# A masked matmul, two layer norms and a 4-bit matmul on eight cores: the order of the first tiles' loads, mask sums and block turns

**Profile.** How to read it: one execution, slowest core, us unless ns; L and a number is a source line. 1 busy time by engine, 2 the same in 40 slices (tenths; PEclk the granted TensorE clock), 3 DMA queues, 4 the chain that set the end, 5 groups by cost and what they waited for, 6 DMA issues and landing times.

```text
span 971.7 us, 13082 instructions; the slowest of 8 cores (970.0 to 971.7 us)
## 1 busy us (share of the span) xinstructions
PE 906.4 (93%) x4148; PEld 409.4 (42%) x4148; DVE 595.9 (61%) x719; ACT 396.6 (41%) x582; POOL 257.1 (26%) x203
## 2 busy tenths in 40 slices
PE   0547999999999999999999999999999999999994
PEld 0113444444444444444444444444444444444442
DVE  3348974555555544543389795967646575664874
ACT  1115354554454555555340232534333351524554
POOL 0000033333333333333679995000000000000000
PEclk9998999999999999999999999999999999999998
DMA  8999999999999999997571345767647273655387
GB/s 266 340 336 339 340 326 343 345 347 326 345 345 337 337 341 343 338 342 246 176 247 66 120 147 169 248 185 241 178 160 248 90 243 131 233 190 184 125 336 309
DMA packets 54534, 250.45 MB, mean 258 GB/s; under 512 B 8000, under 2 KB 24384, under 8 KB 27456
## 3 DMA queue, kind: packets, MB, share of 16 engines
q1 hardware_dynamic: 44960, 181.43, 55.1%
q10 hardware_dynamic: 9504, 68.16, 20.7%
HBM read 224.40 MB, written 16.78 MB: 248 GB/s over the span
## 4 chain that ended last, share of the span: by engine, by line
PE 91%; DMA 7%; SPq 1%; DVE 0%; ACT 0%; issue 0%; DVEq 0%; ACTq 0%
PE ps L865 45%; PE ps L823 44%; DMA hbuf<-xk 3%; DMA ring<-w 3%; PE ps L848 0%; SPq L261 0%; DVE xbuf L393 0%; SPq L249 0%; PE ps L840 0%; PE ps L859 0%; ACT ring L805 0%; ACT ring L670 0%; SPq L242 0%; SPq L254 0%; DVE ring L469 0%
## 5 line engine op out<-in xcount | busy, mean ns | idle before, releaser
L823 PE MATMUL ps<-xbuf,ring 128*128 128x512 bf16 x2048 | 457.7, 387 | 52.8 <-ACT ring L670 39.8
L865 PE MATMUL ps<-ring,hbuf 128*128 128x512 bf16 x2048 | 442.8, 379 | 0.0
L823 PEld LDWEIGHTS ps<-xbuf,ring 128*128 128x128 bf16 x2048 | 202.6, 99 | 307.1 <-issue 74.1
L865 PEld LDWEIGHTS ps<-ring,hbuf 128*128 128x128 bf16 x2048 | 200.5, 98 | 241.2 <-issue 0.6
L382 DVE TENSOR_REDUCE bmr<-ring 128x2 f32<-128x2048 int32 x64 | 146.0, 2282 | 160.8 <-DMA ring<-mk 160.7
L694 ACT ACTIVATE ring<-ring,bm 128x512 bf16<-128x512 f32 x240 | 152.9, 712 | 103.7 <-DMA ring<-w 54.5
L725 ACT CAST ring<-ring 128x2048 bf16<-128x2048 int32 x64 | 121.5, 1901 | 164.8 <-PE ps L865 98.2
L420 DVE TENSOR_SCALAR ring<-ring,shs 128x2048 int32<-128x2048 int32 x64 | 88.5, 1409 | 102.9 <-DMA ring<-pk 102.9
L345 POOL TENSOR_TENSOR acc<-acc,hbuf 128x512 f32<-128x512 f32 x64 | 76.5, 1196 | 195.4 <-DVE hbuf L413 195.4
L349 POOL TENSOR_TENSOR acc<-acc 128x512 f32<-128x512 f32 x64 | 83.1, 1298 | 146.5 <-ACT acc L702 144.8
L702 ACT ACTIVATE acc<-hbuf 128x512 f32<-128x512 bf16 x64 | 39.7, 624 | 115.3 <-DVE hbuf L413 114.5
(11 more groups left out here) (39 smaller groups left out, 136.3 us busy)
## 6 DMA issues: line engine op xcount, KB each, us to landing
ring<-mk SPq DMA_DIRECT2D x64, 1024.0 KB, 13.6
ring<-pk ACTq DMA_DIRECT2D x64, 1024.0 KB, 6.5
ring<-w SPq DMA_DIRECT2D x60, 1024.0 KB, 13.4
hbuf<-xk SPq DMA_DIRECT2D x7, 2048.0 KB, 25.9
out<-ring SPq DMA_DIRECT2D x14, 1024.0 KB, 5.7
xbuf<-ring SPq DMA_DIRECT2D x256, 32.0 KB, 4.6
acc<-szb SPq DMA_DIRECT2D x8, 768.0 KB, 4.2
ring<-w SPq DMA_DIRECT2D x8, 256.0 KB, 26.4
```

Source lines behind the costliest of these rows:

```text
L823: i = e.matmul(ps[bank1(v, h)][:, 0:HW], wm_w(v, c), xt(h, c), start=(c == 0), stop=(c == C - 1), skip_group_check=True)
L865: i = e.matmul(ps[BANK2[j]][:, 0:HW], h_tok(h, v, j % 4), slab(v), start=(v == 0), stop=(v == C - 1), skip_group_check=True)
```

**Starting point.**

- time, median of 3 runs: 972.84 us
- time of the profiled execution: 973.27 us
- span of the profiled execution (slowest core): 971.7 us
- TensorE busy: 906.4 us, 93%
- DVE busy: 595.9 us, 61%
- ACT busy: 396.6 us, 41%
- chain that ended last, TensorE: 91%
- chain that ended last, DMA: 7%
- TensorE idle before the first product's matmuls: 52.8 us

**Computes.**

```python
# x: (2, 4096, 4096) f32; W, mask: (4096, 4096); packed: 4-bit weights, one byte per int32
block_mask = mask.reshape(128, 32, 128, 32).astype(f32).sum(axis=(1, 3)) > 0
w_masked = W * repeat(repeat(block_mask, 32, 0), 32, 1)
x = layernorm(x + einsum('bsk,nk->bsn', x, w_masked))
w4 = (unpack(packed) - zero_point) * scale
x = layernorm(x + einsum('bsi,oi->bso', x, w4) + bias)
```

**Modification.** The last piece of tile 0's weights is loaded ahead of the last piece of x; that piece of x comes in four transfers, with four casts. Tile 2's weights come in four quarters, as tile 1's did. The sums of the mask pieces 8 and 9 (tile 4) are made by ACT, with DVE left to compare them. The turns stand at other places in DVE's order, and the reductions of the pieces 10 and 11 stand ahead of the last two turns. The load of the shift column comes behind the first piece of x.

```diff
+        ACT_MASKS = (8, 9)
+        def nred(i):
+            return i + 1 - sum(1 for k in ACT_MASKS if k <= i)
...
+                if i - 3 in ACT_MASKS:
+                    e.wait_ge(s_ra, 2 * (i - 3 - ACT_MASKS[0]) + 2)
+                elif i >= 3:
+                    e.wait_ge(s_red, nred(i - 3))
...
             def load_w_quarter(j):
+                if j >= 4:
+                    e.wait_ge(s_wf, (NCG, NCG, NCG + 1, NCG + 2)[j - 4])
...
-            e.dma_start(out=shs[:], in_=t_sh.ap()).then_inc(q_sh, 16)
             for i in range(2 * NV0):
                 load_mask(i)
-            for g in range(NCG):
-                if g == NCG - 1:
-                    load_mask(2 * NV0)
-                    load_mask(2 * NV0 + 1)
+            for g in range(NCG - 1):
                 load_x(g)
                 load_w0(g)
+                if g == 0:
+                    e.dma_start(out=shs[:], in_=t_sh.ap()).then_inc(q_sh, 16)
+            load_mask(2 * NV0)
+            load_mask(2 * NV0 + 1)
+            load_w0(NCG - 1)
+            load_x(NCG - 1)
             for j in range(4):
                 load_w_quarter(j)
-            for v in range(NV0 + 1, C):
+            load_mask(4)
+            load_mask(5)
+            for j in range(4, 8):
+                load_w_quarter(j)
+            for v in range(NV0 + 2, C):
...
+            def block_mask(i):
+                e.wait_ge(s_ra, 2 * (i - ACT_MASKS[0]) + 2)
                 e.tensor_scalar(bm[:, 2 * i: 2 * i + 2], bmr[:, 2 * i: 2 * i + 2],
                                 0.0, None, ALU.is_gt).then_inc(s_bm, 1)
...
-                    cast_x_last(0)
-                    cast_x_last(1)
+                    for k in range(4):
+                        cast_x_last(k)
...
             reduce_mask(4)
             reduce_mask(5)
             regroup_x(0, 2)
-            regroup_x(0, 3)
             reduce_mask(6)
             reduce_mask(7)
+            regroup_x(0, 3)
             evict(0)
             regroup_x(1, 0)
             regroup_x(1, 1)
-            reduce_mask(8)
-            reduce_mask(9)
+            block_mask(8)
+            block_mask(9)
+            reduce_mask(10)
+            reduce_mask(11)
             regroup_x(1, 2)
             regroup_x(1, 3)
             evict(1)
-            reduce_mask(10)
-            reduce_mask(11)
             evict(2)
...
+            def sum_mask(i):
+                e.wait_ge(q_m[i % 3], 16 * (i // 3 + 1))
+                for b in range(2):
+                    o = RB_MR + 8192 * (i % 3) + 4096 * b
+                    e.activation(f32_at(o, 1024), i32_at(o, 1024), AF.Copy,
+                                 accum_out=bmr[:, 2 * i + b: 2 * i + b + 1]).then_inc(s_ra, 1)
...
-            for j in range(4):
+            for j in range(8):
                 mask_quarter(j)
-            for v in range(NV0 + 1, 5):
-                mask_w(v)
+            mask_w(3)
+            sum_mask(8)
+            sum_mask(9)
+            mask_w(4)
...
-                    for c in range(4 * cg, 4 * cg + 2):
+                    for c in range(4 * cg, 4 * cg + 4):
+                        e.wait_ge(s_xc, NCG + c % 4)
                         for h in range(2):
-                            g1(0, c, h)
-                    e.wait_ge(s_xc, NCG + 1)
-                    for h in range(2):
-                        for c in range(4 * cg + 2, 4 * cg + 4):
                             g1(0, c, h)
```

More of the change, by code:

```diff
@@ L31, in build_program @@
     t_w0 = nc.dram_tensor("w0", [NCG, 128, 512 * NV0], F32, kind="ExternalInput")
-    t_w2 = nc.dram_tensor("w2", [4, 128, 1024], F32, kind="ExternalInput")
-    t_w1 = nc.dram_tensor("w1", [C - NV0 - 1, 2, 128, 2048], F32, kind="ExternalInput")
+    t_w2 = nc.dram_tensor("w2", [8, 128, 1024], F32, kind="ExternalInput")
+    t_w1 = nc.dram_tensor("w1", [C - NV0 - 2, 2, 128, 2048], F32, kind="ExternalInput")
     t_mk = nc.dram_tensor("mk", [C, 2, 128, 2048], I32, kind="ExternalInput")
@@ L164, in build_program @@
         vh = sorted(((v, h) for v in range(C) for h in range(2)), key=lambda a: idx(*a))
-        NWC = NCG + 4 + 2 * (C - NV0 - 1)
+        NWC = NCG + 8 + 2 * (C - NV0 - 2)
         def wchunk(v, j):
-            return NCG + j if v == NV0 else NCG + 4 + 2 * (v - NV0 - 1) + j
+            return NCG + 4 * (v - NV0) + j if v < NV0 + 2 else NCG + 8 + 2 * (v - NV0 - 2) + j
+        ACT_MASKS = (8, 9)
+        def nred(i):
+            return i + 1 - sum(1 for k in ACT_MASKS if k <= i)
         def w0_at(g):
@@ L174, in w2_at @@
         def w2_at(j):
-            return RB_WR + 8192 + 4096 * j
+            return RB_WR + (8192 + 4096 * j) % 24576
         def wslot(v, j):
-            return (2 * (v - NV0 - 1) + j) % 3
+            return (2 * (v - NV0 - 2) + j + 2) % 3
         def wturn(v, j):
-            return (2 * (v - NV0 - 1) + j) // 3
+            return (2 * (v - NV0 - 2) + j) // 3
         def bank1(v, h):
@@ L192, in build_program @@
         q_x = [sem("q_x%d" % i) for i in range(4)]
-        q_xl = [sem("q_x_last%d" % i) for i in range(2)]
+        q_xl = [sem("q_x_last%d" % i) for i in range(4)]
         q_m = [sem("q_mask%d" % i) for i in range(3)]
         q_w0 = [sem("q_w_beside_x%d" % i) for i in range(4)]
-        q_w2 = [sem("q_w_quarter%d" % i) for i in range(4)]
+        q_w2 = [sem("q_w_quarter%d" % i) for i in range(8)]
         q_w = [sem("q_w%d" % i) for i in range(3)]
@@ L204, in build_program @@
         s_red = sem("s_mask_reduced")
+        s_ra = sem("s_mask_reduced_by_scalar")
         s_bm = sem("s_block_mask")
@@ L239, in load_mask @@
             def load_mask(i):
-                if i >= 3:
-                    e.wait_ge(s_red, i - 2)
+                if i - 3 in ACT_MASKS:
+                    e.wait_ge(s_ra, 2 * (i - 3 - ACT_MASKS[0]) + 2)
+                elif i >= 3:
+                    e.wait_ge(s_red, nred(i - 3))
                 e.dma_start(out=i32_at(RB_MR + 8192 * (i % 3), 2048),
@@ L251, in load_x @@
                 else:
[L252 to L255, removed]
+                    for k in range(4):
+                        o = 4096 * (g % 4) + 1024 * k
+                        e.dma_start(out=hst[:, o: o + 1024],
+                                    in_=t_xk.ap()[g][:, 1024 * k: 1024 * (k + 1)]
                                     ).then_inc(q_xl[k], 16)
@@ L263, in load_w_quarter @@
             def load_w_quarter(j):
+                if j >= 4:
+                    e.wait_ge(s_wf, (NCG, NCG, NCG + 1, NCG + 2)[j - 4])
                 e.dma_start(out=f32_at(w2_at(j), 1024), in_=t_w2.ap()[j]).then_inc(q_w2[j], 16)
             def load_w(v, j):
[L267 to L270, removed]
+                i = 2 * (v - NV0 - 2) + j
+                s = wslot(v, j)
+                e.wait_ge(s_wf, (NCG + 4, NCG + 6, NCG + 8)[i] if i < 3 else NCG + 8 + i - 2)
+                e.dma_start(out=f32_at(RB_WR + 8192 * s, 2048),
+                            in_=t_w1.ap()[v - NV0 - 2, j]).then_inc(q_w[s], 16)
             def load_rows(n):
@@ L382, in reduce_mask @@
                 e.tensor_reduce(bmr[:, 2 * i: 2 * i + 2], src, AX.X, ALU.add).then_inc(s_red, 1)
-                e.wait_ge(s_red, i + 1)
+                e.wait_ge(s_red, nred(i))
+                e.tensor_scalar(bm[:, 2 * i: 2 * i + 2], bmr[:, 2 * i: 2 * i + 2],
+                                0.0, None, ALU.is_gt).then_inc(s_bm, 1)
+            def block_mask(i):
+                e.wait_ge(s_ra, 2 * (i - ACT_MASKS[0]) + 2)
                 e.tensor_scalar(bm[:, 2 * i: 2 * i + 2], bmr[:, 2 * i: 2 * i + 2],
@@ L396, in cast_x_last @@
                 e.wait_ge(q_xl[k], 16)
[L397 to L400, removed]
+                dst = bass.AP(xbuf, (4 * (NCG - 1) + k) * HW,
+                              [[2 * C * HW, 128], [C * HW, 2], [1, HW]])
+                o = 4096 * ((NCG - 1) % 4) + 1024 * k
+                src = hst[:, o: o + 1024].rearrange("p (h s) -> p h s", s=HW)
                 e.tensor_copy(dst, src).then_inc(s_xc, 1)
             def regroup_x(h, q):
-                e.wait_ge(s_xc, NCG + 1)
+                e.wait_ge(s_xc, NCG + 3)
                 o = C * HW // 2 * h + 64 * q
@@ L673, in mask_quarter @@
             def mask_quarter(j):
-                e.wait_ge(s_bm, 4)
+                v = 1 + j // 4
+                e.wait_ge(s_bm, 2 * v + 2)
                 e.wait_ge(q_w2[j], 16)
@@ L678, in mask_quarter @@
                     dst = bass.AP(ring_bf, 4096 + 1024 * j + 32 * b, [[40960, 128], [128, 8], [1, 32]])
-                    i = e.mul(dst, src, bm[:, 4 + b: 5 + b])
+                    i = e.mul(dst, src, bm[:, 4 * v + b: 4 * v + b + 1])
                 i.then_inc(s_wf, 1)
@@ L705, in load_packed @@
                 if i < 3:
-                    e.wait_ge(s_red, 2 * C)
+                    e.wait_ge(s_red, nred(2 * C - 1))
                 else:
@@ L832, in run1 @@
                     if h == 0:
-                        nc_ = 8 if v == NV0 else 16
```

(5 more changed lines are left out.)

**Estimate beforehand.** Transfers were taken to bound the kernel until 77.75 us, then TensorE running without a gap. Sum: 972.8 - 1 (start) + 5.5 (gap) + 1.2 (restart) = 978.5 us, range 972 to 982.5.

**Effect.** The kernel now needs 1.2% more time.

The changed kernel took 984.81 us (median; 984.34 to 985.36): 1.0125 times the kernel before, interval 1.0101 to 1.015, so about 12 us slower. All times and ratios from here on leave out executions that a lower clock of a die made longer, which the 972.84 us of the table before, a median of three, does not. The profiled execution took 985.36 us, its span is 983.8 us.

What follows compares the result with a forecast made beforehand.

Steps and rivals of the forecast that it cites:

- where the gap opens: Tile 4's second half, reached near 130 us, must wait for the second eviction, which frees its bank.
- the gap's term: Before tile 4's second half: second eviction done at 135 to 137 us, TensorE standing about 6 us, 5.5 in the sum.
- the restart: TensorE after standing at tile 4's second half: restarts slowly, 1 to 2 us more, 1.2 in the sum.
- the landing of the masks: Ahead of the second eviction: mask 11 not before about 123 us, more likely by 125; its reduction then takes 2.3 us.
- the gain at the start: At tile 0, two matmuls left instead of eight when x is whole: about 2.5 us saved, 0 to 2 kept.

**Why the direction was right and the size was not.**

The forecast was 978.5 us, with a range of 972 to 982.5; 984.81 us was measured, against 972.64 before.

**The main cause.** The change puts the reductions of two mask pieces on DVE ahead of the last two block turns and of the second eviction, and the mask had not landed. On the slowest core DVE waited 5.92 us for it, evicted at 139.2 us, and TensorE, which needed that bank at 130.58 us, stood for 8.74 us. With the two reductions put behind the eviction again, and all else of the change kept, the kernel took 974.99 us (1.001 times the kernel before, against 1.0125); with this order alone the kernel before took 983.83 us (1.010). So the order is the cause of four fifths to nine tenths of the loss; both directions show it. About two thirds of the gap are the wait: had both masks been there when DVE was free at 119.3 us, the two reductions, the turns and the eviction would have ended near 133.3 us, still about 2.7 us late (an estimate from the lengths in the same trace).

**Right: where the gap opens.** The prediction said that tile 4's second half would wait for the second eviction, near 130 us, with DVE idle for the mask ahead of it, and that nothing later gives the time back. TensorE came at 130.58 us, and the second product still has 0.0 us of idle time. DVE worked in the order of its program: two turns with their data in place since 77 us stood behind a reduction without data. The Trainium skill ("Perfetto Trace Analysis", section "Tensor Engine Instruction (MATMUL, LD_WEIGHTS)") says of the execution queues that ACT, DVE and GpSimd are strict FIFO, first in, first out. The 5.92 us of idle time agree.

**The step that failed: the size of the gap's term.** The prediction took about 6 us of standing, 5.5 in its sum, and 1.2 us for the restart. On the slowest core they measured 8.74 us, and about 2.9 us: the 1664 matmuls from the restart to the first matmul of the layer norm's mean took 362.08 us, where the pace of a long run of the second product (1668 in 360.05 us) gives 359.2. Together 11.6 us instead of 6.7. Over the eight cores the restart cost 1.8 to 2.9 us.

The step behind the gap's size was the landing of the masks. The prediction had mask 11 there by 123 to 125 us, from the bytes ahead of it at the mean rate of transfer, and counted one reduction between that and the turns. On the slowest core mask 10 itself came only at 125.1 us, 16.1 us after its issue, and both reductions (5.0 us with their compares) stood behind it. By the same count of bytes, 38.8 MB at the rates of the page after, mask 10 would have been there near 121 us (an estimate): the mean rate gave the earliest case. And the time is that of the slowest core: the eviction ended between 134.6 and 139.2 us over the eight cores (median 137.2, the late end of the 135 to 137 us predicted), and the core that was last there was the last at the end.

**The restart.** TensorE stood from 130.58 to 139.32 us. From 139 to 143 us the granted clock was 0.50, the level of 1.2 GHz, and nine matmuls started; from 150 us on it was 1.00, the level of 2.4 GHz, with 48 in 10 us. The Trainium skill ("TensorE: Matmul & The Clock Gate", section "What's actually happening") says that the throttled state is the default and that activity releases it. The 0.50 after 8.74 us of standing agrees.

**Also wrong: the gain at the start.** The prediction kept 0 to 2 us, 1 in its sum, for loading tile 0's last weights ahead of the last x piece and that piece in quarters. With the two reductions put back behind the eviction no gain is left: 974.99 us is 1.1 us more than the kernel before (1.000 to 1.002 times). In that run only two matmuls of tile 0 were indeed left when x was whole, and tile 1 began at 80.33 us on the slowest core; in the kernel before the eight matmuls left over ended near 81.2 (77.75 plus eight of 0.43 us, from start to start). But tile 1's first quarter of weights had to be masked behind the last transfer, so TensorE stood for 1.52 us, and it began tile 1 slowly. The windows of TensorE, first of the kernel before, then of the changed kernel with the two reductions put back:

```profile
80.00:84.00 4.00, 4.00 (x15) 1.54 (x13) 4.00 (x2) 4.00 (x11) 0.00 (x0) 0.71 0.98 331
84.00:90.00 6.00, 6.00 (x30) 2.69 (x28) 5.24 (x4) 0.39 (x1) 0.00 (x0) 1.00 0.98 337
```

```profile
80.00:84.00 4.00, 3.67 (x9) 1.31 (x10) 4.00 (x2) 4.00 (x11) 0.00 (x0) 0.50 0.98 332
84.00:90.00 6.00, 6.00 (x27) 2.65 (x26) 5.02 (x4) 0.98 (x3) 0.00 (x0) 0.93 1.00 343
```

In the kernel before, the eight matmuls that were left of tile 0 had run at the slow pace while tile 1's weights were masked; with the new loads tile 1's own matmuls run at it. By 90 us the kernel before had started 43 matmuls of tile 1 (51 from 77.75 us, less eight), the other 36: seven less, 1.5 us at 0.216 us each. From there to the first matmul of the layer norm's mean no matmul waits in either, and that one came 1.1 us later (488.75 us against 487.6, medians of the eight cores). So the start accounts for the 1.1 us; this is read from the traces, and as the new start alone was not run, how it divides among the loads stays open. The gap (8.74 us for 5.5), the restart (2.9 for 1.2) and the start (1.1 lost for 1 gained) are 7.0 us beyond the sum, where the time was 6.3 beyond it; the two times of the kernel before, 1.3 us apart, leave that much open.

**What did not matter.** In the gap ACT stood behind a square that needed the late eviction, tile 5's weights were masked late and the transfers fell to 33 GB/s (139 to 143 us). No matmul waited for it later. ACT's sums did take two reductions (2.29 us each) off DVE, but one of the moved turns now stood behind masks 6 and 7, for which DVE waited 2.85 and 0.73 us. So DVE had the compares of masks 8 and 9 behind it at 119.3 us, no earlier than before (118.6). The first eviction came late by this too, at 110.9 us instead of 105.4, and cost nothing: TensorE asked for its bank only near 123.7 us (an estimate, 32 matmuls of 0.216 us before 130.58).

**What to carry to other kernels.**

On an engine that works in order, put work whose inputs are in place ahead of work that waits for a transfer, above all where an eviction stands behind both: here moving two reductions was worth 1%. Work that is moved off an engine gains nothing there if the next instruction waits for data. For such a wait take the landing on the latest core and not the bound from the mean rate of transfer, and add the slow matmuls behind the gap.

**What the runs showed of the hardware.**

The granted clock of the records doesn't always tell the pace. In the kernel before, on its slowest core, it stands at 1.00 for 40 to 60 us, where bursts of eight matmuls took 3.57 us, 0.45 us each. On another core of the same execution (core 6, the second row) it reads 0.50 from 50 to 60 us, and there too a burst of eight took 3.57 us. The means of the two cores are 0.990 and 0.975, and the core with the lower mean has the shorter span, 970.0 us against 971.7.

```profile
40.00:60.00 20.00, 9.76 (x24) 3.00 (x24) 6.88 (x3) 3.85 (x12) 0.00 (x0) 1.00 1.00 340
50.00:60.00 10.00, 6.64 (x16) 1.80 (x14) 2.29 (x1) 1.28 (x4) 0.00 (x0) 0.50 0.99 339
```

From 90 to 500 us all eight cores of the kernel before stand at 1.00. So the cores' mean clocks differ here mostly by the first stretch, in which TensorE waits for its loads, and the pace is better taken from the starts of the matmuls.
